# Unread products in two waits of the slot list, a root taken from the variance, and another order on VectorE

## What was changed

The change has three parts. TensorE gets 22 products that nobody reads, between the counts of the choices and the products with the slot marks, and 15 more between those and the first turn of gathered rows; each is bf16, 128x128 by 128x512, into a bank that the loop uses later. ScalarE takes the square root of variance plus epsilon from the variance itself, with epsilon as the bias, and VectorE takes the reciprocal of that root and refines it; before, VectorE added epsilon and took the reciprocal first, and ScalarE took the root of that. And the first pair's choice is split: its maxima stay where they were, the rest goes behind the second pair's sum, statistics and scaling. Not shown are the two new tiles (`eps` and `var_eps`), the memset of `eps`, and the two counts of that semaphore, each up by one; `R2` is 5 where `RS` was 6.

```diff
@@ -751,8 +754,9 @@
                 over_state_pairs(act, p, decays)
 
             def second_root(g):
-                act.wait_ge(s_ln2, (2 * TT + RS) * g + 2 * TT + 2)
-                act.activation(rstd2[:, g * TT:(g + 1) * TT], inv_var2[:, g * TT:(g + 1) * TT], ACT.Sqrt).then_inc(s_root, 1)
+                act.wait_ge(s_ln2, (2 * TT + R2) * g + 2 * TT)
+                act.activation(inv_var2[:, g * TT:(g + 1) * TT], mv2[:, g * TT:(g + 1) * TT, 1], ACT.Sqrt,
+                               bias=eps[:]).then_inc(s_root, 1)
 
             def load_table(func, at):
                 act.activation(table_seed[:, at:at + 1], table_seed[:, at:at + 1], func).then_inc(s_seed, 1)
@@ -1030,6 +1034,12 @@
             pe.matmul(ps[:, 3, 0:E * NT], ones[:], flat_mask, start=True, stop=True)
             pe.matmul(ps[:, 3, E * NT:2 * E * NT], trim[:], flat_mask, start=True, stop=True).then_inc(s_cnt, 1)
 
+            def keep_warm(n):
+
+                for _ in range(n):
+                    pe.matmul(ps[:, 1], select[:, 0, :], select[:, 0:4, :].rearrange("p r m -> p (r m)"), start=True, stop=True)
+
+            keep_warm(22)
             pe.wait_ge(s_marks, 1)
             for a in range(NA):
                 mm = pe.matmul(ps[:, 0, 0:S24], in_row[:, a], marks[:, a], start=(a == 0), stop=(a == NA - 1))
@@ -1085,6 +1095,7 @@
                                    start=(it == 0), stop=(it == IT - 1))
                 mm.then_inc(s_down, 1)
 
+            keep_warm(15)
             turn_rows(0)
             before = None
             for s in range(NS):
@@ -1132,17 +1143,22 @@
                 dve.wait_ge(steps, at + 1)
                 dve.reciprocal(inv, m[:, :, 1]).then_inc(steps, 1)
 
-            def refine_root(r, m, inv, steps, at, turn):
-
-                dve.wait_ge(s_root, turn)
-                dve.tensor_tensor(inv, r, r, ALU.mult).then_inc(steps, 1)
-                dve.wait_ge(steps, at + 3)
-                dve.tensor_tensor(inv, inv, m[:, :, 1], ALU.mult).then_inc(steps, 1)
-                dve.wait_ge(steps, at + 4)
-                dve.tensor_scalar(inv, inv, -0.5, 1.5, ALU.mult, ALU.add).then_inc(steps, 1)
-                dve.wait_ge(steps, at + 5)
-                dve.tensor_tensor(r, r, inv, ALU.mult).then_inc(steps, 1)
-                dve.wait_ge(steps, at + RS)
+            def inverse_root(g):
+
+                tiles = slice(g * TT, (g + 1) * TT)
+                at = (2 * TT + R2) * g + 2 * TT
+                root, var, inv = rstd2[:, tiles], var_eps[:, tiles], inv_var2[:, tiles]
+                dve.wait_ge(s_ln2, at)
+                dve.tensor_scalar(var, mv2[:, tiles, 1], EPS, None, ALU.add).then_inc(s_ln2, 1)
+                dve.wait_ge(s_root, 3 + g)
+                dve.reciprocal(root, inv).then_inc(s_ln2, 1)
+                dve.wait_ge(s_ln2, at + 2)
+                dve.tensor_tensor(inv, root, root, ALU.mult).then_inc(s_ln2, 1)
+                dve.wait_ge(s_ln2, at + 3)
+                dve.scalar_tensor_tensor(inv, inv, -0.5, var, ALU.mult, ALU.mult).then_inc(s_ln2, 1)
+                dve.wait_ge(s_ln2, at + 4)
+                dve.scalar_tensor_tensor(root, inv, 1.5, root, ALU.add, ALU.mult).then_inc(s_ln2, 1)
+                dve.wait_ge(s_ln2, at + R2)
 
             def make_u(n):
                 dve.wait_ge(s_half, n + 1)
@@ -1256,20 +1272,17 @@
             def second_stats(g):
 
                 tiles = tiles_of(g)
-                at = (2 * TT + RS) * g
+                at = (2 * TT + R2) * g
                 for t in range(TT):
                     dve.wait_ge(s_x1, 2 * g + t // 2 + 1)
                     dve.bn_stats(stats2[:, g * TT + t], xs[:, g * TT + t]).then_inc(s_ln2, 1)
                 for t in range(TT):
                     dve.wait_ge(s_ln2, at + t + 1)
                     dve.bn_aggr(mv2[:, g * TT + t], stats2[:, g * TT + t]).then_inc(s_ln2, 1)
-                invert_variance(mv2[:, tiles], inv_var2[:, tiles], s_ln2, at + 2 * TT)
-
             def scale_logits(g):
 
                 tiles = tiles_of(g)
-                at = (2 * TT + RS) * g
-                refine_root(rstd2[:, tiles], mv2[:, tiles], inv_var2[:, tiles], s_ln2, at + 2 * TT, 3 + g)
+                inverse_root(g)
                 if g == 0:
                     dve.wait_ge(s_raw, 1)
                     dve.wait_ge(s_rconst, 1)
@@ -1292,13 +1305,16 @@
                 instruction.then_inc(s_rtv, 1)
                 dve.wait_ge(s_rtv, steps[0])
 
-            def choose(g):
-
-                tiles = slice(g * TT, (g + 1) * TT)
+            def largest_of(g):
+
                 dve.wait_ge(s_lt, g + 1)
                 for t in range(g * TT, (g + 1) * TT):
                     dve.max(top8[:, t], vals[:, t, 0:E]).then_inc(s_rtv, 1)
                 steps[0] += TT
+
+            def choose_of(g):
+
+                tiles = slice(g * TT, (g + 1) * TT)
                 dve.wait_ge(s_rtv, steps[0])
                 step(dve.tensor_copy(chosen[:, tiles, 0:TOPK], top8[:, tiles, 0:TOPK]))
                 for t in range(g * TT, (g + 1) * TT):
@@ -1407,11 +1423,13 @@
             scale_logits(0)
             gate_y(PAIRS - 1, 1)
             dve.wait_ge(s_rconst, 18)
-            choose(0)
+            largest_of(0)
             add_x1_of_second_pair()
             second_stats(1)
             scale_logits(1)
-            choose(1)
+            choose_of(0)
+            largest_of(1)
+            choose_of(1)
             step(dve.tensor_tensor(lg_exp[:], vals[:, :, 0:E], over_e(top8[:, :, 0]), ALU.subtract))
             dve.sem_inc(s_lx, 1)
             list_slots()
```

More of the change, by code:

```diff
@@ L20 @@
 WARM_UP = 13
-RS = 6
+R2 = 5
 def xattn_ffn(nc, x, ctx_t, in_proj_t, conv_w_t, channel_rows, x_proj_rows, dt_proj_t, w_gate, w1, w3, w2, out):
@@ L98, in xattn_ffn @@
         minus_one = sb("minus_one", [P, 1])
+        eps = sb("eps", [P, 1])
+        var_eps = sb("var_eps", [P, NT])
         zt = sb("zt", [P, NT, L])
@@ L383, in _ @@
             pool.memset(minus_one[:], -1.0).then_inc(s_pad, 1)
+            pool.memset(eps[:], EPS).then_inc(s_pad, 1)
             pool.memset(ones_f[:], 1.0).then_inc(s_pad, 1)
@@ L672, in _ @@
             neg_a_q = neg_a[:].rearrange("p k (i q) -> p k i q", q=4)
-            act.wait_ge(s_pad, 7)
+            act.wait_ge(s_pad, 8)
             act.wait_ge(s_const_v, 4)
@@ L859, in _ @@
             pe.wait_ge(s_small, 48)
-            pe.wait_ge(s_pad, 6)
+            pe.wait_ge(s_pad, 7)
             for k in range(HK):
```

## The program it belongs to

```python
x = x + ssm(ctx_1024, layernorm(x))          # scan over 256 steps, 256 channels, 16 states, 4 sequences
h = layernorm(x)                             # (x - mean) / sqrt(var + 1e-5), rows of 256
logits = 30 * tanh(h @ w_gate / 30)
probs = softmax(logits)
mask = one_hot(top_k(probs, 2), 8).sum(-2)
out = 0
for e in range(8):
    out += (silu(h @ w1[e]) * (h @ w3[e])) @ w2[e] * (probs * mask)[:, e:e+1]
x = x + out
```

## Where the time went without the edit

| what | value |
|---|---|
| time, median of 3 | 319.69 us (318.32 to 320.89) |
| the profiled execution: its time, and its span in the trace | 320.36 us, 318.6 us |
| TensorE, VectorE, ScalarE, GpSimd busy | 85%, 60%, 44%, 54% of the span |
| last of the router's logits products begun (16, for 1.85 us) | 149.66 us |
| first pair's choice, after its maxima | 149.42 to 150.39 us |
| counts of the choices on TensorE, last one done | 157.60 us |
| first gathered rows landed, first turn of rows starts | 169.70 us |
| granted TensorE clock, share of full speed: 149 to 154, 154 to 176, 176 to 178.5, 178.5 to 190 us | 0.95, 0.50, 0.73, 1.00 |
| DMA traffic, 154 to 158, 158 to 162, 162 to 166, 166 to 169 us | 236, 369, 394, 147 GB/s |

### Its profile

How to read it: one execution, slowest core, us unless ns; L and a number is a source line. 1 busy time by engine, 2 the same in 40 slices (tenths; PEclk the granted TensorE clock), 3 DMA queues, 4 the chain that set the end, 5 groups by cost and what they waited for, 6 DMA issues and landing times.

```text
span 318.6 us, 3190 instructions
## 1 busy us (share of the span) xinstructions
PE 270.4 (85%) x933; PEld 141.3 (44%) x933; DVE 191.0 (60%) x298; ACT 139.1 (44%) x230; POOL 173.3 (54%) x145
## 2 busy tenths in 40 slices
PE   7997698877688998999005999999999999999971
PEld 2433133322233454556002565665655656656640
DVE  1559999999989999999785242232322422323310
ACT  1259669999448756565500112213113122132220
POOL 8239538889997979882005033443516544535131
PEclk9999879999699999799655899999999999999997
DMA  6300799000050000100893003232263242322322
GB/s 226 104 0 0 269 377 343 4 0 0 0 196 1 2 0 0 66 3 1 221 371 83 1 7 61 33 49 51 33 165 50 52 66 35 47 52 33 35 19 30
DMA packets 18160, 24.59 MB, mean 77 GB/s; under 512 B 2152, under 2 KB 13168, under 8 KB 18128
## 3 DMA queue, kind: packets, MB, share of 16 engines
q1 hardware_dynamic: 12128, 17.03, 15.9%
q0 software_dynamic: 4416, 6.03, 12.2%
q10 hardware_dynamic: 1600, 1.33, 1.2%
HBM read 19.02 MB, written 6.42 MB: 80 GB/s over the span
## 4 chain that ended last, share of the span: by engine, by line
PE 53%; DVE 15%; POOL 10%; issue 8%; ACT 6%; DMA 5%; POOLq 1%; ACTq 0%; DVEq 0%
PE ps L1063 24%; PE ps L1083 11%; POOL prod L515 7%; PE ps L921 5%; DMA out<-c_rows,index 3%; DVE ps L1223 3%; ACT w_all L691 3%; PE ps L836 3%; PE ps L1075 3%; DVE w_all L1234 2%; DMA channel<-in_channel_rows 2%; PE ps L877 2%; DVE ctx_pad L1234 1%; DVE tapw L1234 1%; PE ps L1051 1%
## 5 line engine op out<-in xcount | busy, mean ns | idle before, releaser
L1063 PE MATMUL ps<-w_all,c_rows 128*128 (+1 forms) x184 | 89.6, 611 | 0.9 <-DVE c_rows L1423 0.8
L921 PE MATMUL ps<-prod,ident 128*128 128x512 f32 x128 | 65.2, 634 | 2.5 <-POOL prod L515 2.5
L1423 DVE COPY c_rows<-ps 128x256 f32<-128x256 f32 x23 | 9.8, 425 | 90.5 <-PE ps L1051 90.5
L791 ACT ACTIVATE prod<-ps 128x512 f32<-128x512 f32 x23 | 13.7, 597 | 111.0 <-PE ps L1063 111.0
L564 POOL DMA_INDIRECT out<-c_rows,index x15 | 23.7, 1579 | 45.8 <-ACT c_rows L805 27.5
L691 ACT ACTIVATE w_all<-delta,neg_a 128x510 f32<-128x510 f32 x64 | 42.4, 711 | 9.3 <-DVE tapw L1234 4.3
L1063 PEld LDWEIGHTS ps<-w_all,c_rows 128*128 128x128 f32 x184 | 34.2, 196 | 26.6 <-issue 25.5
L1083 PE MATMUL ps<-w_all,c_rows 128*128 (+1 forms) x184 | 43.6, 380 | 0.8 <-ACT c_rows L797 0.8
L515 POOL TENSOR_TENSOR prod<-w_all,c_rows 128x1024 f32<-128x1024 f32 x16 | 37.5, 2354 | 7.6 <-DVE w_all L1234 5.5
L1223 DVE TENSOR_TENSOR ps<-du,ps 128x1024 f32<-128x1024 f32 x32 | 38.7, 1209 | 1.1 <-PE ps L877 0.8
L542 POOL DMA_INDIRECT xg<-normed_rows,index x23 | 23.1, 1003 | 27.1 <-DVE index L1371 20.4
(11 more groups left out here) (219 smaller groups left out, 324.7 us busy)
## 6 DMA issues: line engine op xcount, KB each, us to landing
w_all<-in_w SPq DMA_DIRECT2D x24, 512.0 KB, 7.9
xs<-in_x ACTq DMA_DIRECT2D x2, 512.0 KB, 7.6
sum_rows<-xs SPq DMA_DIRECT2D x2, 512.0 KB, 5.4
normed_rows<-u SPq DMA_DIRECT2D x2, 512.0 KB, 4.8
u<-in_conv_w_t SPq DMA_DIRECT2D x1, 512.0 KB, 5.1
xg<-normed_rows,index POOLq DMA_INDIRECT x23, 2.8
ctx_pad<-in_ctx_t ACTq DMA_DIRECT2D x1, 256.0 KB, 3.6
ctx_pad<-in_ctx_t SPq DMA_DIRECT2D x1, 256.0 KB, 5.9
```

The costliest lines, as they stand in the source:

```text
L791: act.activation(g_tanh[:, s % 2], ps[:, s % 2], ACT.Tanh, scale=0.5).then_inc(s_gt, 1)
L921: mm = pe.matmul(ps[:, et], ident[:], prod[:, et, j], start=False, stop=final and j == 1, skip_group_check=True)
L1063: mm = pe.matmul(ps[:, bank + s % 2], xgt[:, s % 2, k * P:(k + 1) * P], weights_of(e, at + k * I, I), start=(k == 0), stop=(k == HK - 1))
```

## Measured

Faster: a run takes 1.0% less time than it did.

The changed kernel takes 317.07 us, median of seven executions (316.24 to 321.33), against 319.69 us before; the ratio is 0.990, with a 95% interval of 0.9875 to 0.9924. So it is faster, by 2.6 us between the medians and by 2.4 to 4.0 us by the interval. The execution at 321.33 us was a disturbed one and is left out of the ratio; the median of the other six is 316.76 us.

The account below looks back on a forecast made before the run. One serial chain (second pair's statistics, choice, slot list, first gather, expert loop) was taken to bound the kernel, with time saved before the loop coming off the end. 3.3 + 0.2 + 0.7 = 4.2 us; forecast 315.6 us, between 313.8 and 318.3.

Parts of the forecast that it names:

- The clock's term: First slot's two projections on TensorE, eight instructions: at full clock 3.44 us in place of 6.73, a gain of 3.3 us.
- VectorE's term: VectorE's statistics and choice: second pair's sum 0.8 us sooner, root 0.4 us shorter, first choice moved; about 0.7 us gained.
- The small products: The slot list's products and the first turns of rows on TensorE: a gain of about 0.2 us.
- the 15 more take 3.3 us and end before the gathered rows land: Between the products with the marks and the first turn of rows: 15 unread products, 3.3 us, done before rows land.
- The forecast of the 22: Before the marks, from about 156.8 us: some 13 slow, the rest about 0.22 us each; 7.6 us, ended near 164.4.
- The strongest other way: Clock doesn't rise on unread products, 22 delay the marks' products 1.6 us, projections stay slow, 321 us; no own chance.

## Review

### Why the prediction was right, and where it was off

The prediction was 315.6 us, 4.1 us less, with a range of 313.8 to 318.3; measured were 317.07 us. The side and the range held, the size was 1.5 us too large. (Its own sum, 4.2 us, would give 315.5.)

**The main cause.** The kernel got faster mainly because products that nobody reads keep TensorE at work while it waits for the slot list, so that the first slot's eight projections run at full clock: 3.67 us in place of 6.73. Put alone into the kernel before, these products gave 317.56 us against 319.65, 2.1 us less. Without them the changed kernel took 318.62, 1.1 us less than the kernel before: that is the share of VectorE's shorter chain.

**The clock's term** was set at 3.3 us, from 6.73 us at half clock and the 1.72 us that four later instructions take. It measured 3.06 us, as the eight took 3.67 us and not 3.44; four projections that begin after a wait take 1.95 us in the same traces and not 1.72, which is the likely reason. Of the two groups of products the 15 behind the marks do the work: with them alone the kernel took 317.69 us, with the 22 alone 318.95 us, since the clock had fallen back by the time of the projections. The 95% intervals of these two ratios overlap (0.992 to 0.998 and 0.995 to 1.000), so the reading rests on the traces more than on the times.

The Trainium skill, "TensorE: Matmul & The Clock Gate", section "What's actually happening", says that the default state is throttled and that activity releases it. The trace of the kernel before agrees (granted clock 0.50 from 154 to 176 us, 1.00 from 178.5), and so do the 15 products alone, which began at half clock and ended at full.

**VectorE's term** was set at 0.7 us: the second pair's sum 0.8 us sooner, the root 0.4 us shorter, and the first pair's choice, 0.95 us, of which 0.58 falls into a wait for ScalarE. These parts make 0.83, not 0.7. From the last sum of scan products to the count of the choices the trace went from 11.01 to 10.31 us: 0.70. All of it came by the second pair's sum, which waits 0.35 us for TensorE in its new place; from that sum to the pair's maxima the time stayed (5.20 and 5.21 us), since the shorter root paid for the moved choice. The root and the order were not run apart.

**The small products** were given 0.2 us. The 16 products with the marks went from 0.61 to 0.56 us, and in the kernel before the turn of the first rows isn't on the chain at all: it ended at 170.39 us, and VectorE was busy with the routing weights until its copy of the turned rows at 170.63. The chain there goes through these weights and not, as the prediction had it, through the first gather. So the term was nearly nothing.

**The step that failed**: "the 15 more take 3.3 us and end before the gathered rows land". In the trace of the changed kernel they took 4.94 us and ended at 170.41. The rows were there by about 169.0, an estimate from the start of the gather at 166.06 us and the 2.98 us from there to the turn in the kernel without products. VectorE was done with the weights at 170.02 and waited 0.72 us for the turn. The forecast of the 22 was off as well: the clock rose sooner than forecast, they took 6.17 us in place of 7.6, and TensorE idled 1.89 us before the marks. Then the clock fell, inside the 15, and most of them ran at half of it. From the counts to the first projection the changed kernel took 0.67 us longer than the kernel before (14.54 against 13.87). With 30 products in the first wait the clock stayed up, the 15 took 3.40 us and 0.45 of the 0.67 us came back in the trace, though not in the median (317.15 us).

**The sum of the measured terms** is 3.06 + 0.70 - 0.67 = 3.09 us. The spans of the two profiled executions differ by 3.4 us and their times by 3.28, since 0.14 us is lost ahead of the change and 0.44 us is saved in the tail of scatter-adds behind the loop, which the change doesn't touch (from the loop's last projection to the end 21.47 and 21.03 us). The medians differ by 2.62 (2.93 without the execution at 321.33 us), because the profiled execution of before lay 0.67 us above its median and the one after on its own. The prediction took terms of one long execution off a median. That execution had a mean granted clock of 0.928. Of the executions of the same kernel beside the experiments, the eight between 320.5 and 322.5 us had 0.928 or 0.929 and the seven under 319 us 0.937 to 0.948, so the longer ones tend to be those with more time at half clock; where in the kernel they had it, one trace can't tell.

The strongest other way, a clock that does not rise on unread products and 321 us, did not come in any of the five traces of kernels with them. Its price also left out the 15: at 0.43 us each they take 6.4 us, where TensorE idled 3.63 us between the marks and the gathered rows.

### What to carry to other kernels

Where TensorE waits on another engine's serial work and then has to run dense, idle work that keeps its clock up can pay, but it has to reach up to the dense work: here a first burst alone, which ended 7 us ahead of it, brought no gain that the times show (318.95 us with it, 318.62 without any). Fillers stand in the engine's order, so count them at half clock too, and end them where the real work becomes ready even then. Before a shorter chain on one engine is counted, look at which wait ends last at the join: with 30 products in the first wait the fillers ended at 169.39 us, the gathered rows were taken up at 169.67 and VectorE was done with the weights at 170.68, and only the last of them set the start.

### What the runs showed of the hardware

The clock's changes did not keep to the same place from run to run. With products beginning at 156.85 us it rose between 159 and 160 us in the changed kernel (granted clock 0.79 in that stretch), and with 30 products beginning at 157.27 it was 0.50 until 161 and 1.00 from there. Where the projections themselves began at half clock, it rose between 177 and 178 us after a start at 171.20 (before), between 176 and 177 after 170.68 (without products), and between 173 and 174 after 170.48 (first group alone).

The Trainium skill, "TensorE: Matmul & The Clock Gate", section "What's actually happening", says that what watches TensorE's activity is free-running and doesn't restart with a kernel, so that the moment depends on where the first product falls. The traces agree as far as they go: like starts had unlike rises.

The clock also fell while products ran, between 166 and 167 us in the changed kernel; it had still been full through the 1.89 us of idle time and the 16 narrow products before. With 1.72 us of idle time in the kernel with the products alone it stayed full. One trace each, but the length of the idle time alone doesn't decide: earlier in the changed kernel TensorE fell idle at 151.63 us, and the clock fell between 152 and 153 (granted clock 0.79), after some 1 us. What else decides was not told apart.
